# An attention phase whose value products are formed tile by tile, with three score banks and two banks for z

**Trace summary.** The page is one execution under the profiler, slowest core; times in us unless marked ns, Lnnn a source line. Parts: engine busy times, 40 slices in busy tenths (PEclk is TensorE's granted clock), DMA queues, the critical chain, the costliest instruction groups (busy, mean ns, idle before and its releaser), DMA issues. The chain is left out here.

```text
span 3220.3 us, 62037 instructions
## 1 busy us (share of the span) xinstructions
PE 2611.4 (81%) x19360; PEld 1583.6 (49%) x19360; DVE 2212.6 (69%) x4318; ACT 1827.8 (57%) x3235; POOL 1884.3 (59%) x1944
## 2 busy tenths in 40 slices
PE   7688787887888778887788778865998899899993
PEld 2344444444444444444444444433444666677772
DVE  6387877877778778788788787866577444445552
ACT  1276676776767667677677676765000444444441
POOL 5376666766666667667676676653110566566662
PEclk9789998999999999999899999987998899999997
DMA  5132121121121211112112122122531788888887
GB/s 173 40 91 65 37 67 59 48 66 41 59 66 41 71 51 56 60 40 69 60 48 67 41 66 63 40 80 62 219 113 41 206 210 180 195 193 200 184 185 219
DMA packets 188115, 311.85 MB, mean 97 GB/s; under 512 B 18560, under 2 KB 119808, under 8 KB 181312
## 3 DMA queue, kind: packets, MB, share of 16 engines
q1 hardware_dynamic: 149344, 214.31, 20.7%
q0 software_dynamic: 37632, 91.25, 14.2%
q10 hardware_dynamic: 864, 3.03, 0.3%
HBM read 357.28 MB, written 122.70 MB: 149 GB/s over the span
## 5 line engine op out<-in xcount | busy, mean ns | idle before, releaser
L871 POOL TENSOR_TENSOR a<-a,sign 128x512 f32<-128x512 f32 (+3 forms) x640 | 641.9, 1028 | 561.5 <-ACT a L764 549.1
L691 DVE SCALAR_TENSOR_TENSOR wt_lo<-p_turn,wt_hi 128x512 f16<-128x512 f32 (+3 forms) x640 | 370.6, 607 | 378.5 <-ACT wt_hi L775 374.6
L775 ACT ACTIVATE wt_hi<-p_turn 128x512 f16<-128x512 f32 (+3 forms) x640 | 328.7, 543 | 476.2 <-PE p_turn L543 474.1
L543 PE MATMUL p_turn<-ident_a,a 128*128 128x128 f32 x2176 | 364.0, 287 | 89.5 <-DVE wt_lo L691 56.1
L543 PEld LDWEIGHTS p_turn<-ident_a,a 128*128 128x128 f32 x2176 | 268.3, 147 | 228.0 <-issue 105.4
L1442 PE MATMUL p_up<-xd_hi,wd 128*128 128x128 f16 x3840 | 347.4, 222 | 40.2 <-issue 17.1
L1412 POOL DMA_INDIRECT scratch_sum<-y,tok_at x160 | 253.9, 1587 | 200.4 <-ACT y L1481 116.7
L500 PE MATMUL p_proj<-x_hi,w_hi 128*128 128x512 f16 x512 | 221.5, 433 | 155.5 <-DVE by_sin L630 108.1
L1442 PE MATMUL p_up<-xd_lo,wd 128*128 128x128 f16 x1920 | 337.9, 222 | 0.0
L1442 PEld LDWEIGHTS p_up<-xd_hi,wd 128*128 128x128 f16 x3840 | 305.6, 99 | 47.5 <-issue 31.4
L665 DVE TENSOR_REDUCE total<-a 128x1 f32<-128x128 f32 (+15 forms) x256 | 326.6, 1276 | 0.3 <-POOL a L871 0.3
(11 more groups left out here) (184 smaller groups left out, 6383.1 us busy)
## 6 DMA issues: line engine op xcount, KB each, us to landing
wd<-scratch_wsplit SPq DMA_DIRECT2D x160, 1280.0 KB
we_in<-in_wexp SPq DMA_DIRECT2D x256, 160.0 KB, 2.4
scratch_wsplit<-we SPq DMA_DIRECT2D x256, 160.0 KB, 2.2
scratch_z<-z_half SPq DMA_DIRECT2D x64, 256.0 KB, 2.0
zs<-scratch_z SPq DMA_DIRECT2D x16, 1024.0 KB, 10.9
w_in<-in_wqkv SPq DMA_DIRECT2D x16, 768.0 KB, 4.2
sum<-scratch_sum SPq DMA_DIRECT2D x8, 1024.0 KB, 8.1
scratch_sum<-in_zero SPq DMA_DIRECT2D x18, 256.0 KB, 4.9
```

The source lines that it names most:

```text
L543: last = pe.transpose(p_turn[s][:, j * P:(j + 1) * P], a[i % 4][:, (b + j) * P:(b + j + 1) * P], ident[:, :])
L691: v.scalar_tensor_tensor(wt_lo[:, b:b + m, cols], p_turn[(bank_no(p) + n) % 2][:, 0:m * P].rearrange("p (j n) -> p j n", j=m), PS, wt_hi[: ...
L775: act.activation(wt_hi[:, b:b + m, i % 4 * P:(i % 4 + 1) * P], p_turn[(bank_no(p) + n) % 2][:, 0:m * P].rearrange("p (j n) -> p j n", j=m) ...
L871: pool.tensor_tensor(a[i % 4][:, cols], a[i % 4][:, cols], sign[i % 4][:, cols], ALU.mult).then_inc(signed_done, 1)
```

**Timings so far.**

| | before |
|---|---|
| median of 3 runs | 3217.49 us (3211.44 to 3218.7) |
| profiled execution | 3222.11 us |
| its span | 3220.3 us |
| TensorE matmul busy | 2611.4 us (81%) |
| VectorE busy | 2212.6 us (69%) |
| ScalarE busy | 1827.8 us (57%) |
| GpSimd busy | 1884.3 us (59%) |
| mean granted TensorE clock | 0.933 |

**Reference program.**

```python
q = jnp.einsum('bpd,hde->bphe', resid_pre, W_Q) + b_Q    # k, v alike
q = _apply_rotary(q, cos, sin)                           # k alike
scores = jnp.einsum('bqhd,bkhd->bhqk', q, k) / ATTN_SCALE
scores = jnp.where(causal[None, None], scores, 0)
max_v = jnp.max(jnp.abs(scores), axis=-1, keepdims=True)
sgn = jnp.sign(scores)
attn_w = sgn * jnp.exp(sgn * scores - max_v)
attn = attn_w / (jnp.sum(jnp.abs(attn_w), axis=-1, keepdims=True) + 1e-06)
z = jnp.einsum('bkhd,bhqk->bqhd', v, attn)
```

**Modification.** Scores are formed in three buffers of 512 columns, so a long tile has up to four chunks in place of two, and ScalarE takes absolute value and sign chunk by chunk. z gets two banks; the row of inverses of a group goes into the bank that the group's values do not use. The values of a tile are formed one step after the tile was turned, with its own 128 queries as moving columns, from two buffers of turned weights for single tiles in place of one for 512 queries. The order of the steps on TensorE, VectorE and ScalarE is written anew.

```diff
--- before.py
+++ after.py
@@ -58,7 +58,7 @@
 def chunks(i):
 
     w = P * (i + 1)
-    return [(0, w)] if w <= 1024 else [(0, 1024), (1024, w - 1024)]
+    return [(c, min(512, w - c)) for c in range(0, w, 512)]
 
 
 def banks(i):
@@ -83,9 +83,24 @@
 
 NCH = chunk_no(NT)
 NBK = bank_no(NT)
-LONG = [i for i in TILES if len(chunks(i)) == 2]
+LONG = [i for i in TILES if len(chunks(i)) > 2]
 NLONG = 2 * len(LONG)
 NPB = 3 * NB
+
+
+def score_bank(parity, j):
+
+
+    return (j + parity) % 3
+
+
+def chunks_before(h, parity, j):
+
+
+    if j >= 3:
+        return NCH * h + j - 2
+    before = [c for c in range(NCH) if score_bank(1 - parity, c) == score_bank(parity, j)][-1]
+    return NCH * (h - 1) + before + 1
 
 
 def embed_phase(nc, d, x_hi, x_lo, early):
@@ -310,16 +325,16 @@
         inv_total = sb("inv_total", [P, 4])
         diag = sb("diag", [P, 4, P])
         inv_row = sb("inv_row", [P, 512])
-        wt_hi = sb("wt_hi", [P, NT, 512], F16)
-        wt_lo = sb("wt_lo", [P, NT, 512], F16)
+        wt_hi = [sb(f"wt_hi{i}", [P, NT, P], F16) for i in range(2)]
+        wt_lo = [sb(f"wt_lo{i}", [P, NT, P], F16) for i in range(2)]
         z = sb("z", [P, 512])
         z_half = sb("z_half", [P, 2, 512], F16)
         we_in = [sb(f"we_in{i}", [P, PIECE]) for i in range(2)]
         we = [sb(f"we{i}", [P, 2, PIECE], F16) for i in range(2)]
-        p_score = [ps(f"p_score{i}", [P, 1024]) for i in range(2)]
+        p_score = [ps(f"p_score{i}", [P, 512]) for i in range(3)]
         p_turn = [ps(f"p_turn{i}", [P, 512]) for i in range(2)]
         p_proj = ps("p_proj", [P, 512])
-        p_z = ps("p_z", [P, 512])
+        p_z = [ps(f"p_z{i}", [P, 512]) for i in range(2)]
 
         consts_set = sem("b_consts_set")
         mask_done = sem("mask_done")
@@ -513,21 +528,16 @@
                 i = TILES[p]
                 if i % 4 == 0 and quarter == 0:
                     pe.wait_ge(proj_split, NPB * h + 3 * (i // 4) + 2)
-                c0 = 512 * quarter
-                m = min(512, P * (i + 1) - c0)
-                if m <= 0:
+                if quarter >= len(chunks(i)):
                     return
-                n = quarter // 2
-                no = NCH * h + chunk_no(p) + n
-                s = (chunk_no(p) + n) % 2
-                if quarter % 2 == 0:
-                    wait(pe, sign_done, no - 1)
-                o = c0 % 1024
+                c0, m = chunks(i)[quarter]
+                j = chunk_no(p) + quarter
+                s = score_bank(parity, j)
+                wait(pe, sign_done, chunks_before(h, parity, j))
                 for x, (qx, kx) in enumerate(((q_hi, k_hi), (q_hi, k_lo), (q_lo, k_hi))):
-                    last = pe.matmul(p_score[s][:, o:o + m], qx[parity][:, i * P:(i + 1) * P],
+                    last = pe.matmul(p_score[s][:, 0:m], qx[parity][:, i * P:(i + 1) * P],
                                      kx[parity][:, c0:c0 + m], start=(x == 0), stop=(x == 2))
-                if o + m == chunks(i)[n][1]:
-                    last.then_inc(scores_done, 1)
+                last.then_inc(scores_done, 1)
 
             def turn(h, p, n):
 
@@ -545,26 +555,30 @@
                 last.then_inc(wt_turned, 1)
 
             def row_of_inverses(h, g):
+
                 pe.wait_ge(diag_done, 4 * h + g + 1)
                 wait(pe, z_read, 4 * h + g)
-                pe.matmul(p_z[:, :], ones[:, :], diag[:, :, :].rearrange("p j n -> p (j n)"), start=True,
+                pe.matmul(p_z[(g + 1) % 2][:, :], ones[:, :], diag[:, :, :].rearrange("p j n -> p (j n)"), start=True,
                           stop=True).then_inc(inv_row_done, 1)
 
-            def values(h, parity, q, quarter):
-
-                g = GROUPS[q]
-                if quarter > g:
+            def values(h, parity, p, quarter):
+
+                i, q = TILES[p], p // 4
+                if quarter >= len(banks(i)):
                     return
                 if quarter == 0:
-                    pe.wait_ge(inv_row_copied, 4 * h + q + 1)
-                    pe.wait_ge(proj_split, NPB * h + 3 * g + 3)
-                    pe.wait_ge(wt_split, NBK * h + bank_no(4 * q + 4))
-                for b in range(4 * quarter, 4 * quarter + 4):
-                    o = max(0, b - 4 * g) * P
-                    for p, (vx, wx) in enumerate(((v_hi, wt_hi), (v_hi, wt_lo), (v_lo, wt_hi))):
-                        last = pe.matmul(p_z[:, o:], vx[parity][:, b, :], wx[:, b, o:], start=(b == 0 and p == 0),
-                                         stop=(b == 4 * g + 3 and p == 2))
-                if quarter == g:
+                    if p % 4 == 0:
+                        wait(pe, z_read, 4 * h + q - 1)
+                        wait(pe, inv_row_copied, 4 * h + q)
+                    pe.wait_ge(proj_split, NPB * h + 3 * (i // 4) + 3)
+                    pe.wait_ge(wt_split, NBK * h + bank_no(p + 1))
+                b0, m = banks(i)[quarter]
+                cols = slice(i % 4 * P, (i % 4 + 1) * P)
+                for b in range(b0, b0 + m):
+                    for x, (vx, wx) in enumerate(((v_hi, wt_hi), (v_hi, wt_lo), (v_lo, wt_hi))):
+                        last = pe.matmul(p_z[q % 2][:, cols], vx[parity][:, b, :], wx[p % 2][:, b, :],
+                                         start=(b == 0 and x == 0), stop=(b == i and x == 2))
+                if i % 4 == 3 and b == i:
                     last.then_inc(pv_done, 1)
 
             for k in range(NPB):
@@ -573,20 +587,27 @@
             def step(h, parity, i, prev):
                 filler = filler_at(h, i, 0, prev)
                 fill = lambda quarters: project(filler[0], (parity + filler[1]) % 2, filler[2], quarters) if filler else None
-                for n in range(4):
-                    if i < NT:
-                        scores(h, parity, i, n)
-                    if got := group_at(h, i, LAG + 1, prev):
-                        values(got[0], (parity + got[1]) % 2, got[2], n)
-                    if n == 2:
-                        if got := group_at(h, i, LAG, prev):
-                            row_of_inverses(got[0], got[2])
-                        fill((0,))
-
-                    if got := lagged(h, i, LAG, prev):
-                        turn(got[0], got[2], n)
-                    if n == 2:
-                        fill((1,))
+                behind = lagged(h, i, LAG, prev)
+                turned = lagged(h, i, LAG + 1, prev)
+                score = lambda n: scores(h, parity, i, n) if i < NT else None
+                flip = lambda n: turn(behind[0], behind[2], n) if behind else None
+                value = lambda n: values(turned[0], (parity + turned[1]) % 2, turned[2], n) if turned else None
+                score(0)
+                flip(0)
+                score(1)
+                flip(1)
+                value(0)
+                value(1)
+                score(2)
+                if got := group_at(h, i, LAG, prev):
+                    row_of_inverses(got[0], got[2])
+                fill((0,))
+                flip(2)
+                score(3)
+                fill((1,))
+                flip(3)
+                value(2)
+                value(3)
                 fill((2, 3))
 
             heads(pe, step)
@@ -638,9 +659,9 @@
             def maximum_first(h, p):
 
                 i = TILES[p]
-                if len(chunks(i)) == 1:
+                if i not in LONG:
                     return
-                v.wait_ge(abs_done, NCH * h + chunk_no(p) + 1)
+                v.wait_ge(abs_done, NCH * h + chunk_no(p) + 2)
                 v.tensor_reduce(parts[:, i % 4, 0:1], a[i % 4][:, 0:1024], AX.X, ALU.max).then_inc(part_done, 1)
 
             def maximum(h, p):
@@ -650,7 +671,7 @@
                 tri = a[i % 4][:, P * i:P * (i + 1)]
                 v.tensor_tensor(tri, tri, mask[:, :], ALU.mult).then_inc(masked, 1)
                 v.wait_ge(masked, NT * h + p + 1)
-                if len(chunks(i)) == 2:
+                if i in LONG:
                     v.tensor_reduce(parts[:, i % 4, 1:2], a[i % 4][:, 1024:P * (i + 1)], AX.X, ALU.max).then_inc(part_done, 1)
                     v.wait_ge(part_done, NLONG * h + 2 * LONG.index(i) + 2)
                     v.tensor_reduce(bias[:, i % 4:i % 4 + 1], parts[:, i % 4, :], AX.X, ALU.max,
@@ -687,37 +708,43 @@
                     b, m = banks(i)[n]
                     no = NBK * h + bank_no(p) + n
                     v.wait_ge(wt_hi_done, no + 1)
-                    cols = slice(i % 4 * P, (i % 4 + 1) * P)
                     v.scalar_tensor_tensor(
-                        wt_lo[:, b:b + m, cols], p_turn[(bank_no(p) + n) % 2][:, 0:m * P].rearrange("p (j n) -> p j n", j=m),
-                        PS, wt_hi[:, b:b + m, cols], ALU.mult, ALU.subtract).then_inc(wt_split, 1)
+                        wt_lo[p % 2][:, b:b + m, :], p_turn[(bank_no(p) + n) % 2][:, 0:m * P].rearrange("p (j n) -> p j n", j=m),
```

(67 more changed lines are left out.)

**Forecast.** Waits between in-order engines bound the attention; half of the 1.6 us idle a step, less added work, gives about 0.4 us a step, 7 us a head, 110 us for 16 heads: 3110 us, range 3015 to 3225.

**Outcome.** Faster: a run takes 6.7% less time than it did.

The changed kernel takes 2996.54 us (median of 4 executions, 2984.06 to 3003.18) against 3214.47 us for the kernel before, measured beside it: a ratio of 0.9329, with a 95% interval of 0.9303 to 0.9356, or 218 us less. The forecast was 110 us less; the time lies under the forecast range.

A forecast was written before the change was run, and what follows sets the result against it.

The forecast's parts named there:

- What bounds the attention: Attention steps: no engine is full; in-order engines waiting for each other bound them, 8.0 us a step against some 6.4 of work.
- TensorE's work with 128 columns: Attention matmuls on TensorE: 408 blocks a head at 0.06 us, at most 24 us against some 22; up to 2 added.
- ScalarE's 16 more chunks a head: Score reads on ScalarE: each chunk read twice, 32 more reads, costing about 4 to 6 us a head, with slack left.
- The second z bank: Ahead of the values on TensorE: removes the wait for the row of inverses, 10.2 us in two heads.
- Values ahead of the projection quarter: Values ahead of each step's first projection quarter: remove part of TensorE's 18.9 us wait, in two heads, for VectorE's bank read.
- Half of the idle time out of reach: Attention step: half of the idle 1.6 us was taken as not to be gained.
- The added work taken off in full: Attention step: added work subtracted from the reachable idle time, leaving a gain of about 0.4 us a step.
- The rival: Values ahead of last two projection quarters lengthen VectorE's loop; ScalarE reads delay turned weights: 0.2 us/step more, 3270 us; slower: 0.18.
- the rival's other half: Extra ScalarE reads delay the turned weights; with the longer projection loop, 0.2 us more a step; chance of slower 0.18.

**Why the prediction missed the size.**

**The main cause.** The gain is idle time of TensorE. From the first to the last group's z it was idle for 425.9 us before and for 213.6 us after, 212 us less, while its busy time stayed (1635.5 and 1630.1 us). In a step inside the attention it was idle for 1.59 us before and 0.79 us after: the wait for VectorE to read the projection bank fell from 0.83 to 0.22 us, and the wait for the row of inverses ahead of the values, 0.32 us, is gone. What each part of the change gives is told by kernels with only some of the parts:

- Spread values: with values by groups put back into the changed kernel (and with them one buffer of weights and another place on TensorE) it took 3217.95 us, and the whole gain was lost. In the old order, with both new sets of banks, spreading the values brought the time from 3135.80 to 3045.26 us, 91 us. With spread values that all stand behind the time in which VectorE reads the bank, the changed kernel took 3057.61 us: the place is worth 61 us, so covering that wait is not all that the spreading does.
- The second z bank: with three score banks alone the kernel took 3226.67 us, with the second z bank besides 3135.80 us, again 91 us. The three score banks by themselves cost about 0.4%.
- The new order: 49 us, from 3045.26 to 2996.54 us, once the values are spread. With values by groups the new order of ScalarE and VectorE (and one swap on TensorE) was 82 us slower than the old one; which of its moves does either was not tried.

The shares depend on the order in which the parts are put on. They are also not idle time alone. Between the first and the last z of the profiled executions, spreading the values in the old order took 55 us off TensorE's idle time and 41 us off its busy time, at a granted clock of 0.94 and then 0.96, and the new order 93 us off its idle time, of which 54 us came back as busy time at 0.93.

**What bounds the attention: right.** The prediction said that no engine is full and that waits between in-order engines set the step. In 1600 us inside the attention TensorE was busy for 1290 us before and VectorE for 1262; after, for 1430 and 1400, since more steps fit into the same stretch. The granted clock in it was 0.94 in both.

**TensorE's work with 128 columns: right.** Up to 2 us a head were allowed for. Starts 0.05 to 0.06 us apart and an unchanged busy time of 6.6 us a step show that it was hardly anything. The Trainium skill (TensorE: Matmul & The Clock Gate, Back-to-back issue gap) gives some 81 ns for a sustained stream of weight loads and 128-column matmuls, and some 56 ns for the gap of an isolated matmul, with nothing counted for the loads. By the first figure 408 matmuls would cost an estimated 10 us a head more than by the second. The trace shows the second one in a stream where each matmul has its own load, and the measurement decides.

**ScalarE's 16 more chunks a head: too high.** They were priced at 4 to 6 us a head, from durations; the fixed part of 107 ns that the prediction read from them gives 3.4 us for 32 reads, less than it wrote. What counts is the distance of starts. The timeline of ScalarE before:

```profile
1105.68 1.04 ACT L758 ACTIVATE a<-p_score 128x1024 f32<-128x1024 f32 x1
1106.59 1.05 ACT L759 ACTIVATE sign<-p_score 128x1024 bf16<-128x1024 f32 x1
```

and after:

```profile
1102.47 0.62 ACT L786 ACTIVATE a<-p_score 128x512 f32<-128x512 f32 x1
1102.95 0.63 ACT L787 ACTIVATE sign<-p_score 128x512 bf16<-128x512 f32 x1
1103.42 0.64 ACT L803 ACTIVATE wt_hi<-p_turn 128x512 f16<-128x512 f32 x1
```

A read of 1024 columns is followed after 0.91 us, one of 512 after 0.48 us: cut in two it costs 0.05 us more, so 32 more reads cost about 1.6 us a head. In the whole attention ScalarE's busy time rose from 1447.2 to 1473.8 us on 252 steps, 0.11 us a step or 1.7 us a head. The Trainium skill (ScalarE: Activation LUTs, What ACT_TABLE_LOAD costs) says that activations in sequence overlap, by some 93 ns. The trace agrees that they do; here it is 0.62 - 0.48 = 0.14 us.

**The second z bank: right.** The wait of 10.2 us in two heads, 82 us in 16, was said to go. It did go, and about 91 us came with it, of which 61 us are TensorE's idle time and 28 us its busy time.

**Values ahead of the projection quarter: right in kind.** They were said to cover part of TensorE's wait for the projection bank. That wait fell from 0.83 to 0.22 us a step. With all values put behind it, it was 0.61 us a step, and the kernel took 3057.61 us in place of 2996.54. This kernel also lets VectorE wait longer for the projection, so the cover alone may be worth less than 61 us.

**Half of the idle time out of reach: right by luck.** Of the 1.6 us a step, 0.8 were taken as reachable, and 0.81 us were gained. But no wait was added up to give the half. It contains the new order, which the prediction put at nothing without a reason and which gave 49 us, and it is net of the scores' longer wait for their bank (0.04 and then 0.14 us a step), which was not foreseen.

**The added work taken off in full: this step failed.** The prediction subtracted the added work of TensorE and ScalarE, some 0.4 us a step, from those 0.8 us, and so came to 0.4 us a step and 110 us. It added up the work of two engines that run side by side and took the sum off a gain in waiting, although neither of them was full. The runs show that the term was small: TensorE's busy time did not grow, and ScalarE's grew by 0.11 us a step on an engine that is busy for 5.88 of 7.37 us. Three score banks alone, with all the extra chunks, took 3226.67 us against 3208.63 us for the kernel before, 18 us or 0.07 us a step. Without the subtraction the sum would have been 0.8 us on 256 steps, 205 us, near the measured 218.

**The rival: not what came.** Values ahead of the last two projection quarters were feared to lengthen the loop from the projection to its reading. With all values there VectorE's wait for the first projection shape rose from 11.9 to 49.6 us in 1600 us, and the kernel was 61 us slower than the changed one, but still faster than the kernel before. In the changed kernel only the third and fourth quarters stand there; what they cost was not tried. The extra ScalarE reads, the rival's other half, are within the 18 us of the three score banks alone.

**What to carry to other kernels.**

When no engine is full, price a change by the idle time in the step and by which wait it covers, and do not take added work off that gain unless the engine that does it bounds the step. Price a chunk that is cut in two by the distance between the starts of two such instructions, not by their durations, which overlap. Spread work that is ready over all steps rather than doing it in one out of four, then put it where another engine holds the only bank, and look at the order inside the step again once it is spread.

**What the hardware showed besides.**

After some waits TensorE's matmuls run at the lower of its two clock levels (1.2 and 2.4 GHz). In the changed kernel it had waited 2.52 us for a score bank and, soon after, 1.24 us for the inverses; then the timeline reads:

```profile
1105.59 0.63 PE L515 MATMUL p_proj<-x_hi,w_hi 128*128 128x512 f16 x1
1106.02 0.63 PE L515 MATMUL p_proj<-x_hi,w_lo 128*128 128x512 f16 x1
...
1107.18 0.38 PE L515 MATMUL p_proj<-x_hi,w_lo 128*128 128x512 f16 x1
1107.39 0.38 PE L515 MATMUL p_proj<-x_lo,w_hi 128*128 128x512 f16 x1
```

The same matmuls start 0.43 us apart at first and 0.21 us apart later. So a wait like this costs more than its own length. Not every wait does: in the kernel before TensorE had waited 0.85 us for the inverses at 1031.34 us, and the 512-column matmuls behind it start 0.21 us apart:

```profile
1031.34 0.38 PE L565 MATMUL p_z<-wt_hi,v_hi 128*128 128x512 f16 x1 [0.85 <-ACT inv_row L783]
1031.55 0.38 PE L565 MATMUL p_z<-wt_lo,v_hi 128*128 128x512 f16 x1
```

The mean granted clock of the stretch from 200 to 1800 us did not rise when the idle time was halved, 0.94 before and after. With spread values in the old order it was 0.97, and TensorE's busy time 1352.97 / 212 = 6.38 us a step; over the whole span the four executions of that kernel were granted 0.950 to 0.953, those of the changed kernel 0.933 to 0.944. Why that order, with more idle time, was granted more is open.
